# A first bias taken as a maximum with a fixed tile, constants in packed transfers, normalisations in halves, and a new order of the work items

**Trace summary.** One profiled execution on the slowest core, in us unless ns is written; L12 is line 12 of the kernel. 1 busy time (PEld: TensorE's weight loads), 2 busy tenths in 40 slices (PEclk: granted clock), 3 DMA queues, 4 the chain that ended last, 5 costly groups with the idle time before them and its releaser, 6 DMA issues.

```text
span 794.5 us, 14137 instructions
## 1 busy us (share of the span) xinstructions
PE 755.1 (95%) x4948; PEld 677.5 (85%) x4948; DVE 645.0 (81%) x1884; ACT 619.5 (78%) x1406; POOL 59.6 (7%) x49
## 2 busy tenths in 40 slices
PE   2799999999999999999999999999999999999886
PEld 2588888899898989889898998989898898988875
DVE  4668886889779897889878897798978898787876
ACT  2757779697978889597986979788895979869656
POOL 1100110010100101001100101001010011000010
PEclk9999999999999999999999999999999999999989
DMA  7100000100040000400022000400004000110011
GB/s 230 42 7 1 28 1 24 57 1 28 2 132 2 8 21 1 133 1 28 1 62 73 0 28 1 133 1 4 25 1 133 1 27 2 50 32 1 5 49 54
DMA packets 52580, 28.43 MB, mean 36 GB/s; under 512 B 1440, under 2 KB 51616, under 8 KB 52512
## 3 DMA queue, kind: packets, MB, share of 16 engines
q1 hardware_dynamic: 52512, 27.55, 11.7%
HBM read 19.15 MB, written 8.39 MB: 35 GB/s over the span
## 4 chain that ended last, share of the span: by engine, by line
PE 71%; DVE 13%; ACT 9%; DMA 3%; issue 2%; SPq 1%; DVEq 0%
PE ps_b L462 5%; PE ps_a L462 5%; PE ps_b L474 5%; PE ps_a L474 5%; PE ps_b L463 5%; PE ps_a L463 5%; PE ps_b L410 3%; PE ps_a L486 3%; PE ps_b L486 3%; PE ps_a L487 3%; PE ps_a L494 3%; ACT gates_a L569 3%; PE ps_b L487 3%; PE ps_b L494 3%; DMA x_norm_b<-in_x 2%; PE ps_a L410 2%
## 5 line engine op out<-in xcount | busy, mean ns | idle before, releaser
L569 ACT ACTIVATE gates_b<-ps_b,bias 128x256 f32<-128x256 f32 (+2 forms) x312 | 158.9, 566 | 46.1 <-PE ps_b L494 39.5
L569 ACT ACTIVATE gates_a<-ps_a,bias 128x256 f32<-128x256 f32 (+2 forms) x312 | 158.0, 568 | 33.3 <-PE ps_a L494 27.4
L462 PE MATMUL ps_a<-h_hi_a,W_x_hi 128*128 128x256 f32 (+2 forms) x312 | 104.1, 346 | 4.5 <-DVE h_hi_a L689 3.5
L462 PE MATMUL ps_b<-h_hi_b,W_x_hi 128*128 128x256 f32 (+2 forms) x312 | 104.0, 346 | 4.3 <-DVE h_hi_b L689 3.1
L463 PE MATMUL ps_b<-h_hi_b,W_x_lo 128*128 128x256 f32 (+2 forms) x312 | 99.0, 330 | 0.0
L463 PE MATMUL ps_a<-h_hi_a,W_x_lo 128*128 128x256 f32 (+2 forms) x312 | 98.5, 328 | 0.0
L474 PE MATMUL ps_b<-h_lo_b,W_x_hi 128*128 128x256 f32 (+2 forms) x312 | 74.3, 334 | 0.4
L474 PE MATMUL ps_a<-h_lo_a,W_x_hi 128*128 128x256 f32 (+2 forms) x312 | 73.5, 331 | 0.0
L462 PEld LDWEIGHTS ps_b<-h_hi_b,W_x_hi 128*128 128x128 f32 x312 | 59.4, 190 | 10.6 <-issue 4.8
L462 PEld LDWEIGHTS ps_a<-h_hi_a,W_x_hi 128*128 128x128 f32 x312 | 58.9, 189 | 10.0 <-issue 3.8
L486 PE MATMUL ps_b<-t_hi_b,W_h_hi 128*128 128x256 f32 (+2 forms) x192 | 62.9, 334 | 3.0 <-DVE t_hi_b L689 3.0
(11 more groups left out here) (170 smaller groups left out, 1850.6 us busy)
## 6 DMA issues: line engine op xcount, KB each, us to landing
x_norm_b<-in_x SPq DMA_DIRECT2D x8, 512.0 KB, 6.1
x_norm_a<-in_x SPq DMA_DIRECT2D x8, 512.0 KB, 7.2
x_res_b<-in_x SPq DMA_DIRECT2D x8, 512.0 KB, 4.6
x_res_a<-in_x SPq DMA_DIRECT2D x8, 512.0 KB, 5.0
out_x<-xo_b SPq DMA_DIRECT2D x8, 512.0 KB, 3.2
out_x<-xo_a SPq DMA_DIRECT2D x8, 512.0 KB, 3.2
hn_a<-in_WihT SPq DMA_DIRECT2D x2, 256.0 KB, 3.7
hT_a<-in_WhhT SPq DMA_DIRECT2D x1, 256.0 KB, 4.6
```

The lines of the kernel that those rows point to most:

```text
L462: mm(ps, W_x_hi[:, c:c + P], x_hi, start=True, stop=False)
L569: nc.scalar.activation(S.gate[scratch(k)][:, gate, 0:w], S.ps[block.bank][:, 0:w], ACT.Tanh, bias=bias[:, c:c + 1], scale=1.0 if gate == G ...
```

**Timings so far.**

| what | value |
| --- | --- |
| time, median of 3 | 797.37 us (797.17 to 798.6) |
| profiled execution | 796.98 us, of which the span of the trace is 794.5 us |
| TensorE (PE) busy | 755.1 us, 95% |
| VectorE (DVE) busy | 645.0 us, 81% |
| ScalarE (ACT) busy | 619.5 us, 78% |
| GpSimd (POOL) busy | 59.6 us, 7% |
| share of the chain that ended last | PE 71%, DVE 13%, ACT 9%, DMA 3%, issue 2% |

**Reference program.**

```python
# x: 128 batches of 128 x 128, adj: 128 x 128, all fp32
h = max(layernorm(x), 0)
h = relu(adj @ (h @ Wg0 + bg0))            # H below
h = relu(adj @ (h @ Wg1 + bg1))            # M, then R below
for p in 1..4:                             # LSTM over windows of p rows
    last = lstm_last(Wih[p-1], Whh[p-1], bih[p-1], bhh[p-1], windows of p rows of h)
    h[every p-th row] = last
x = x + h
h = max(layernorm(x), 0)
Wh = h @ W; e = leaky_relu(Wh @ a1 (rows) + Wh @ a2 (columns)); masked where adj == 0
x = x + softmax(e) @ Wh
```

**Patch.** Relu(z + B) is max(z, -B) + B. The kernel now makes -B (neg_B, from adj and bg0) once, takes H as max(z, -B) on VectorE in place of a second matmul and a Relu on ScalarE, and puts the missing B @ Wg1 into the bias of M (M_bias). The constants come in the transfers early, late and bg1, issued by ScalarE, and four transfers of LSTM weights; the first x of both streams comes in halves, ahead of all else on SyncE. Each normalisation is done in two halves of four batches, from the moments on, and -mean, var + eps and the shift are made on GpSimd. The item lists are new: START, LOOP and END now have lists of their own, each item with the round that it belongs to, and one semaphore count for each stream and engine instead of one for each part. The store of the last round goes in three pieces. The diff, cut to its core:

```diff
 elif kind == "H":
-    take(pe, S, r, parts, mine[0])
-    wait_emptied(pe, S, r, S.blocks[f"U.{k}"][0])
-    ps = S.ps[mine[0].bank][:, :]
-    mm(ps, Wg0_sb[:, :], half(S.U, k), start=True, stop=False)
-    mm(ps, b0_rows[:, :], r_rows[:, :], start=False, stop=True).then_inc(S.filled[part], 1)
+    b = block(item)
+    take(pe, S, b)
+    wait_emptied(pe, S, block(f"U.{k}"))
+    mm(S.ps[b.bank][:, :], Wg0_sb, half(S.U, k), start=True, stop=True).then_inc(S.filled, 1)
...
-            elif kind == "H":                                  # ScalarE
-                empty(mine[0], half(S.h1, k), ACT.Relu)
+            elif kind == "H":                                  # VectorE
+                nc.vector.tensor_tensor(by_batch(half(S.h1, k), BB), by_batch(S.ps[b.bank][:, :], BB),
+                                        neg_B[:, :].unsqueeze(1).to_broadcast([P, BB, P]), ALU.max)\
+                    .then_inc(S.emptied["dve"], 1)
...
+            elif kind == "bias" and k == 0:                    # VectorE
+                dve.wait_ge(prep_mm, 1)
+                nc.vector.tensor_scalar(neg_B[:, :], A.ps[0][:, 0:P], b0_column, -1.0, ALU.mult, ALU.mult)\
+                    .then_inc(neg_B_ready, 1)
+            elif kind == "bias" and k == 1:
+                nc.vector.tensor_tensor(M_bias[:, :], bg1_bc[:, :], A.ps[1][:, 0:P], ALU.subtract)\
+                    .then_inc(M_bias_ready, 1)
...
         def pool_norm(pool, N, g, piece):
-            if piece == 5:
-                pool.wait_ge(N.var_ready, g + 1)
-                nc.gpsimd.tensor_tensor(N.rstd[:, :], N.var[:, :], neg_half[:, :], ALU.pow).then_inc(N.rstd_ready, 1)
+            if piece in (6, 7):
+                h = piece - 6
+                c = slice(h * BB, (h + 1) * BB)
+                pool.wait_ge(N.moments_ready, 2 * g + h + 1)
+                nc.gpsimd.tensor_scalar(N.neg_mean[:, c], N.mv[:, c, 0], -1.0, None, ALU.mult)
+                nc.gpsimd.tensor_scalar(N.var[:, c], N.mv[:, c, 1], EPS, None, ALU.add).then_inc(N.var_ready, 1)
+                pool.wait_ge(N.var_ready, 2 * g + h + 1)
+                nc.gpsimd.tensor_tensor(N.rstd[:, c], N.var[:, c], neg_half[:, c], ALU.pow).then_inc(N.rstd_ready, 1)
+                pool.wait_ge(N.rstd_ready, 2 * g + h + 1)
+                nc.gpsimd.tensor_tensor(N.shift[:, c], N.neg_mean[:, c], N.rstd[:, c], ALU.mult)\
+                    .then_inc(N.shift_ready, 1)
...
-            load_norm(B, 0)
-            sp.dma_start(adjT_sb[:, :], adjT).then_inc(consts_in, 16)
-            sp.dma_start(b0_raw[:, :], bg0.unsqueeze(0).to_broadcast([P, P])).then_inc(consts_in, 16)
...
+            for S in (B, A):
+                load_norm(S, 0, 0, BB, S.x_first_in)
+                load_norm(S, 0, BB, GB)
+            for p in range(1, MAX_SKIP + 1):
+                first = max(0, 2 * p - 3)
+                source = lstm[:, first * GATES * P:(2 * p - 1) * GATES * P].rearrange("p (h c) -> p h c", c=GATES * P)
+                sp.dma_start(raw[p - 1], source).then_inc(weights_in[p - 1], 16)
...
+            act.dma_start(early_sb[:, :], early).then_inc(early_in, 16)
+            act.dma_start(late_sb[:, :], late).then_inc(late_in, 16)
+            act.dma_start(bg1_bc[:, :], bg1.unsqueeze(0).to_broadcast([P, P])).then_inc(bg1_in, 16)
...
+PROGRAM = merge(START_TURNS, START, 0)
+for period in range(1, ROUNDS - 1):
+    PROGRAM += merge(LOOP_TURNS, LOOP, period)
+PROGRAM += merge(END_TURNS, END, ROUNDS - 1)
```

More of the change, by code:

```diff
@@ L85, in split, with placed, merge @@
     return kind, int(number) if number else 0
[L88 to L101, removed]
+def placed(word, base):
+    at = max(word.find("+"), word.find("-"))
+    return (word, base) if at < 0 else (word[:at], base + int(word[at:]))
+def merge(turns, table, base):
+    words = {name: iter(table[name]) for name in "AB"}
+    return [(name, *placed(next(words[name]), base)) for name in turns]
+PROGRAM = merge(START_TURNS, START, 0)
+for period in range(1, ROUNDS - 1):
+    PROGRAM += merge(LOOP_TURNS, LOOP, period)
+PROGRAM += merge(END_TURNS, END, ROUNDS - 1)
 def gates_in(item):
@@ L119, in plan_blocks @@
+def plan_blocks(stream):
+    at, plan = {}, []
+    for name, item, g in PROGRAM:
+        if name != stream:
+            continue
+        at[item, g] = len(at)
         kind, number = split(item)
         if kind in EMPTIER:
-            name, members, emptied_in = item, [number], {"R": "r", "S": "add"}.get(kind, kind)
-            made = [(number, f"{emptied_in}.{number}")]
+            made = [(item, number, item, {"R": "r", "S": "add"}.get(kind, kind) + f".{number}")]
         elif kind == "x":
-            name, made = f"g.{number}", [(m, f"{k}.{number}") for k in "gqo" for m in gates_in(f"{k}.{number}")]
+            made = [(f"g.{number}", m, *[f"{k}.{number}"] * 2) for k in "gqo" for m in gates_in(f"{k}.{number}")]
@@ L125, in plan_blocks @@
         elif kind in ("g", "q", "o") and STEPS[number][1] == 0:
-            name, made = f"g.{number}", [(m, item) for m in gates_in(item)]
+            made = [(f"g.{number}", m, item, item) for m in gates_in(item)]
         else:
[L128 to L135, removed]
@@ L154, in merge @@
[L154 to L172, removed]
@@ L182 @@
[L182 to L188, removed]
+            made = []
+        for block_name, j, filled_in, emptied_in in made:
+            plan.append(Block(block_name, j, g, EMPTIER.get(kind, "act"), filled_in, emptied_in, len(plan)))
@@ L238, in build @@
             S.plan = PLANS["AB"[s]]
-            S.blocks = {item: [b for b in S.plan if b.item == item] for item in {b.item for b in S.plan}}
+            S.block = {(b.name, b.j, b.group): b for b in S.plan}
+            S.lead = {}
+            for name, item, g in PROGRAM:
+                if name == "AB"[s] and split(item)[0] in ("g", "q", "o"):
+                    S.lead.setdefault((split(item)[1], g), item)
             S.x_res = sb("x_res_" + c, [P, COLS])
@@ L398, in pe_item, with wait_filled, wait_emptied, later @@
-        def pe_item(pe, S, r, item, parts):
+        def wait_filled(eng, S, block):
+            eng.wait_ge(S.filled, block.filling)
+        def wait_emptied(eng, S, block):
+            eng.wait_ge(S.emptied[block.engine], block.emptying)
+        def later(*blocks):
+            return max(blocks, key=lambda b: b.emptying)
+        def take(pe, S, block):
+            if block.nth >= NBANK:
+                wait_emptied(pe, S, S.plan[block.nth - NBANK])
+        def leads_step(S, item, g):
+            return S.lead[split(item)[1], g] == item
@@ L399, in pe_item @@
+        def pe_item(pe, S, g, item):
             mm = nc.tensor.matmul
             kind, k = split(item)
-            mine = S.blocks.get(item)
-            part = part_of(item)
-            q = r - 1 if part == ATT else r
-            def by_four(block, lhs, rhs):
-                take(pe, S, r, parts, block)
-                for b in range(BB):
-                    c = (block.j * BB + b) * P
-                    last = mm(S.ps[block.bank][:, b * P:(b + 1) * P], lhs[:, c:c + P], rhs[:, :],
-                              start=(b == 0), stop=True, skip_group_check=True)
-                last.then_inc(S.filled[part], 1)
@@ L414, in transposed, with block @@
-            def transposed(block, src, j):
-                take(pe, S, r, parts, block)
-                for b in range(BB):
-                    c = (j * BB + b) * P
-                    last = nc.tensor.transpose(S.ps[block.bank][:, b * P:(b + 1) * P], src[:, c:c + P], ident[:, :])
-                last.then_inc(S.filled[part], 1)
-            if kind == "U":
-                pe.wait_ge(S.norm[0].done, 2 * r + k + 1)
-                by_four(mine[0], S.hn, adjT_sb)
-            elif kind == "H":
-                take(pe, S, r, parts, mine[0])
-                wait_emptied(pe, S, r, S.blocks[f"U.{k}"][0])
-                ps = S.ps[mine[0].bank][:, :]
-                mm(ps, Wg0_sb[:, :], half(S.U, k), start=True, stop=False)
-                mm(ps, b0_rows[:, :], r_rows[:, :], start=False, stop=True).then_inc(S.filled[part], 1)
+            def block(name, j=None):
+                return S.block[name, split(name)[1] if j is None else j, g]
@@ new lines, in by_four, with transposed @@
+            def by_four(b, lhs, rhs):
+                take(pe, S, b)
+                for n in range(BB):
+                    c = (k * BB + n) * P
+                    last = mm(S.ps[b.bank][:, n * P:(n + 1) * P], lhs[:, c:c + P], rhs,
+                              start=(n == 0), stop=True, skip_group_check=True)
+                last.then_inc(S.filled, 1)
+            def transposed(b, src):
+                take(pe, S, b)
+                for n in range(BB):
+                    c = (k * BB + n) * P
+                    last = nc.tensor.transpose(S.ps[b.bank][:, n * P:(n + 1) * P], src[:, c:c + P], ident[:, :])
+                last.then_inc(S.filled, 1)
@@ L430, in pe_item @@
             elif kind == "M":
```

(200 more changed lines are left out.)

566 lines of the change are left out of this document (249 added, 317 removed).

**After the run.** The kernel now needs 5.7% less time.

The changed kernel takes 752.09 us (median of 4 runs, 751.52 to 753.02) against 797.57 us (797.17 to 798.6) for the kernel before: a ratio of 0.943, with an interval of 0.941 to 0.945.

What follows compares the result with a forecast made beforehand. The prediction took TensorE as the bound in the middle of the kernel. From 797.4 us it took 7.4 (bias matmuls), 8 (start) and 3 (drain), giving 779 us, likely between 768 and 789.

Steps and rivals of the forecast that it cites:

- The step that failed: Middle of the kernel: TensorE, busy 99.24 of 100 us, is the bound; small shifts between other engines should not show.
- The bias matmul: Middle rounds: 32 second matmuls of H go, each worth 0.23 us of TensorE time, 7.4 us in all.
- the rival: Seven rounds: TensorE waits some 3.5 us each for H's maximum behind LSTM work on VectorE; 804 us; chance of slower 0.07.
- The start: Start of the kernel: first H about 6 us sooner, and 2 us more from the second stream, 8 us.
- The drain: End of the kernel: halves save about half of a 3.19 us normalising piece, and the last store is split; 3 us.

**Why the time fell by 45 us and not by 18.**

**The main cause is the new order of the items.** With every part of the change in place but the items in their old order, the kernel took 800.2 us, 0.3% more than before the change (interval 0.2 to 0.5%); with the new order too, 752.1 us. Given the other parts, the order is worth 48 us, and in the old order the other parts bring nothing. Some 3 of the 48 us go with a lower granted clock: the old-order kernel took 797.3 us at a clock of 1.000. With the old order put back in the six middle rounds alone the kernel took 0.9745 of the time before (778.9 against 799.1 us on that chip): 25 of the 48 us belong to the middle rounds and 23 to the first and last. The new order was not run with all of the old parts. Two of them were put back under it, and neither takes its gain away: with a bias-sized matmul in each H the kernel took 0.954 of the time before, with H emptied by ScalarE 0.944. What the order gives with whole normalisations or the old transfers stays open.

**The step that failed: TensorE, busy for 99.24 of 100 us, was taken as the bound, so that only its own work would count and small shifts between the other engines would not show.** The new order of the middle rounds was given no term in the sum on this ground, and the order of the first and last rounds none either. But the records of matmuls overlap, and they hide short stops. In the kernel before, the steps of four 256-column matmuls in a row and the next:

```profile
436.16 0.65 PE L474 MATMUL ps_b<-h_lo_b,W_x_hi 128*128 128x256 f32 x4
437.14 0.39 PE L486 MATMUL ps_b<-t_hi_b,W_h_hi 128*128 128x256 f32 x1 [0.33 <-DVE t_hi_b L689]
```

The distance of the two starts is 0.98 us for four matmuls that step by 0.12 us elsewhere, so 0.5 us are lost, of which the view shows 0.33. What TensorE waited for here, t_hi_b, stood in VectorE's fixed order behind work of the other stream. The chain of waits leading there reads (start, us, what):

```profile
424.96 0.60 DVE U_a L637
425.56 0.42 DVE t_lo_b L692
425.98 0.06 DVE var_a L614
426.04 0.55 DVE mv_a L616 x8
426.59 0.58 DVE hn_b L702
427.17 0.60 DVE top_b L706
427.76 0.60 DVE U_a L637
...
435.39 0.69 DVE cell_a L666
436.08 0.00 DVE h_hi_a L689
436.09 0.25 issue
436.34 0.43 DVE gates_b L685
436.77 0.02 issue
436.79 0.30 DVE t_hi_b L689
437.09 0.04 issue
437.14 0.39 PE ps_b L486
```

Pieces of A's graph part, normalisation and LSTM and of B's attention and LSTM follow each other on an engine that was only 85% busy, and from 424.96 to 437.14 us all but 0.39 us of the chain runs through VectorE and ScalarE, not TensorE. The Trainium skill, "Perfetto Trace Analysis", section "Identifying the Most-Contended Engine", says that matmul occupancy is no good measure of how near a kernel is to its limit, and points instead to the share of peak arithmetic that is reached and to the busy share of weight loads. This case agrees: over 250 to 350 us matmul busy time rose by 0.8% (99.24 to 100.00), that of weight loads by 2.2% (89.87 to 91.89), and the matmuls done by 2.7%. The Trainium skill, "PSUM — Partial Sum Buffer", section "Engine vs sequencer instructions", calls the queues of VectorE, ScalarE and GpSimd strict first-in first-out; the shift that was ready at 9.0 us in the kernel before and was made at 14.9 us, behind A's statistics that waited for a transfer, is this rule at work.

A round of the new order takes 90.0 us, and 90.9 us with a bias-sized matmul back in each H. The kernel before, with TensorE work of that same size, took 92.9 us. So 2.0 us of each round were lost that this work doesn't explain, in rounds that looked full. Counted by undisturbed steps of the matmuls, a round holds about 88.9 us of TensorE work, and 89.8 us with the bias matmuls: the new rounds lose 1.1 us, those of the kernel before 3.1 us. Why the new order loses less was seen only at single places like the one above; no run took it apart.

**The bias matmul: the size was right, the place where it counts was not.** The forecast was 32 x 0.23 = 7.4 us. With such a matmul added to the new kernel the time rose by 8.3 us (9.0 by the ratios); with it taken out of the kernel before, it fell by only 4.1 us (2.4 to 5.8). Work taken from TensorE pays in full only where nothing else holds it up.

**The maximum on VectorE: the rival was real, and was hidden by the order.** The prediction named as the strongest way to the other side that TensorE would wait for a maximum behind LSTM work, some 3.5 us in each of seven rounds. In the old order it does: the mean round takes 94.7 us there against 92.9 us before, although it holds 0.9 us less of TensorE work, and 4.7 of the 9.9 us of waits that the profile shows between 100 and 700 us are M waiting for the maximum. By the steps (an estimate), the time lost between 200 and 600 us rose by 11.1 us, 4 us of it ahead of matmuls of U and M. How much of these 2.7 us a round is the maximum's, and how much that of the other parts, was not taken apart by a run. In the new order the view shows no such wait, and H emptied by ScalarE took 0.944 of the time before against 0.943, within the intervals.

**The start: forecast 8 us, measured 15.4.** That is the gain when the first 40 us of TensorE work are done. 6.2 us of it are there with the old order too (69.7 to 63.5 us). They can come from early transfers of x, packed constants and the short chain for the bias, which no run took apart, and up to 1.7 us of them may be the clock: in the trace before, but not in those of the changed kernel and the old-order one, the granted clock is 0.50 (1.2 GHz) from 37.84 to 41.26 us, and 512-column matmuls there start 0.43 us apart in place of 0.23. The other 9.2 us came with the order. The forecast was the first H about 6 us sooner, and 2 us from the second stream. B's first H did come at 14.05 us in place of 20.99, but A's came at 18.25 us in place of 43.45, and with the new parts in the old order still at 36.22 us. So the second stream's early start is the order's, and that is where the forecast was short. A single moved transfer, A's x ahead of the constants in the kernel before, gave 2.8 us (1.4 to 4.2).

**The drain: forecast 3 us, measured about 4.1** from 680 us of TensorE work to the end. The size came out in part by luck. The forecast rested on normalisations in halves and a split store, but with both in place and the old order this stretch takes about 50 us, against 52.3 before and 48.2 after, so about half of the gain came only with the new order. From the last LSTM matmul to the end, where the halves were to pay, the traces show 1.2 us less (31.1 to 29.8 us). The granted clock bears on it too: it was 0.50 for 6.8 us of the drain before and for 3.4 us after, and sixteen 130-column matmuls took 3.67 us at this clock and 2.29 us at the full one. No run took the halves or the store out alone.

In sum, the forecast of 7.4 + 8 + 3 = 18 us stands against 23.8 + 15.4 + 4.1 = 43.3 us of the traces. The middle was short by 16 us and the start by 7. With the old order there is no such surplus: between 40 and 680 us of work that kernel took about 682 us, 9 us longer than the kernel before, and it gained 6.2 us at the start.

**What to carry to other kernels.**

A matmul engine that is 99% busy by its records may still lose 2 to 3% of every round. Before taking it as the bound, divide the distance between two same items of successive rounds by the sum of undisturbed steps of its matmuls: here 92.9 over 89.8 us before and 90.0 over 88.9 us after. When a kernel runs by a fixed merged order, the order is a part with a price of its own: the same parts were 0.3% slower or 5.7% faster with one or the other order, and no part should be judged in an order that was not made for it.

**What the runs showed of the hardware that was not expected.**

- A 512-column fp32r matmul cost 0.24 us where TensorE was the bound and gave back 0.13 us (4.1 / 32) where it was not; its record read 0.79 to 0.80 us in both.
- The power on GpSimd took 1.06 to 1.18 us in the mean for four columns and 1.70 to 1.93 us for eight, so two halves cost more than a whole. With the small operations of the halves (0.24 to 0.34 us each in the mean) POOL went from 59.6 to 126.4 us of busy time, and in the middle rounds of the new order, from 100 to 700 us, the view shows no wait of TensorE from it.
- A's first x was issued at 8.0 us before and landed at 13.7 us; its first half, issued at 1.8 us in the kernel after, among other transfers, took until 9.9 us. Asked for 6.2 us sooner, it came 3.8 us sooner, though it was only half as large.
- Where the granted clock was 0.50, from 37.84 to 41.26 us in the kernel before, 512-column fp32r matmuls started 0.43 us apart in place of 0.23. In the ten us ahead of this stretch TensorE had been busy for 7.37 us.
